# Output projection in fp16 parts, and a last sequence with a share of POOL's and ACT's work on DVE

**Profile.** How to read it: one execution, slowest core, us unless ns; L and a number is a source line. 1 busy time by engine, 2 the same in 40 slices (tenths; PEclk the granted TensorE clock), 3 DMA queues, 4 the chain that set the end, 5 groups by cost and what they waited for, 6 DMA issues and landing times.

```text
span 849.7 us, 26950 instructions
## 1 busy us (share of the span) xinstructions
PE 741.8 (87%) x11394; PEld 544.4 (64%) x11394; DVE 702.6 (83%) x1198; ACT 531.7 (63%) x625; POOL 389.1 (46%) x306
## 2 busy tenths in 40 slices
PE   0067977999999999977799999999999999999993
PEld 0066967999999999976455555554555555555441
DVE  6896654778788778888678999999999999999885
ACT  2392755887888788775446555566555665556661
POOL 0341212222322232235268766686667866677641
PEclk9998897999999999987999999999999999999997
DMA  8993776999999998793100111101111011100001
GB/s 336 347 254 103 179 162 150 212 218 229 225 227 219 231 224 175 169 224 108 50 0 2 50 50 50 50 0 49 49 49 38 11 49 49 49 29 21 25 25 50
DMA packets 55368, 100.69 MB, mean 119 GB/s; under 512 B 5664, under 2 KB 41376, under 8 KB 53280
## 3 DMA queue, kind: packets, MB, share of 16 engines
q1 hardware_dynamic: 53952, 97.94, 45.4%
q10 hardware_dynamic: 1376, 2.23, 0.7%
HBM read 89.92 MB, written 27.01 MB: 138 GB/s over the span
## 4 chain that ended last, share of the span: by engine, by line
PE 45%; DVE 25%; POOL 16%; issue 9%; ACT 2%; DMA 2%; SPq 0%; POOLq 0%; DVEq 0%; ACTq 0%
PE ps L696 17%; PE ps L682 15%; POOL arena L629 14%; DVE arena L1196 7%; PE ps L815 6%; PE ps L822 5%; DVE u_maxima L924 2%; DVE arena L1193 2%; DVE arena L1153 2%; PE ps L793 2%; DVE arena L1178 2%; DVE arena L1172 2%; DVE arena L978 1%; DMA arena<-in_wv_n 1%; POOL arena L636 1%
## 5 line engine op out<-in xcount | busy, mean ns | idle before, releaser
L682 PE MATMUL ps<-arena 128*128 128x96 f16 x3072 | 142.1, 210 | 61.8 <-DVE arena L978 49.6
L696 PE MATMUL ps<-arena 128*128 128x64 f16 (+3 forms) x6144 | 174.2, 183 | 18.8 <-issue 10.5
L629 POOL TENSOR_TENSOR arena<-arena 128x512 f16<-128x512 f32 x128 | 178.9, 1429 | 14.9 <-ACT arena L516 14.4
L696 PEld LDWEIGHTS ps<-arena 128*128 128x128 f16 x6144 | 171.8, 98 | 19.9 <-issue 15.8
L682 PEld LDWEIGHTS ps<-arena 128*128 128x128 f16 x3072 | 137.4, 100 | 64.2 <-issue 56.5
L822 PE MATMUL ps<-arena 128*128 128x512 f16 x768 | 173.2, 379 | 2.9 <-POOL arena L629 2.9
L815 PE MATMUL ps<-arena 128*128 128x512 f16 x768 | 170.8, 379 | 2.5 <-DVE arena L1178 1.6
L593 POOL TENSOR_TENSOR arena<-arena 128x512 f16<-128x512 f32 x32 | 40.9, 1279 | 241.2 <-ACT arena L459 241.2
L1185 DVE TENSOR_TENSOR arena<-arena 128x512 f32<-128x512 f32 x128 | 137.7, 1128 | 10.8 <-POOL arena L629 9.0
L512 ACT ACTIVATE arena<-ps,read_factor 128x512 f32<-128x512 f32 x128 | 88.0, 687 | 76.7 <-PE ps L815 59.6
L822 PEld LDWEIGHTS ps<-arena 128*128 128x128 f16 x768 | 74.0, 98 | 90.5 <-POOL arena L629 9.6
(11 more groups left out here) (109 smaller groups left out, 748.3 us busy)
## 6 DMA issues: line engine op xcount, KB each, us to landing
arena<-kpad_dram SPq DMA_DIRECT2D x192, 256.0 KB, 5.7
kpad_dram<-ksplit_dram SPq DMA_DIRECT2D x64, 256.0 KB, 6.1
qy<-in_uT SPq DMA_DIRECT2D x8, 1024.0 KB, 17.1
arena<-in_u SPq DMA_DIRECT2D x16, 512.0 KB, 4.2
out<-arena SPq DMA_DIRECT2D x16, 512.0 KB, 3.0
arena<-in_k SPq DMA_DIRECT2D x2, 512.0 KB, 5.1
ksplit_dram<-arena ACTq DMA_DIRECT2D x2, 512.0 KB, 3.9
arena<-in_wfT SPq DMA_DIRECT2D x1, 1024.0 KB, 8.6
```

Source lines behind the costliest of these rows:

```text
L629: nc.gpsimd.tensor_tensor(h16[:, 1, f], h_square[:, f % 4], h16[:, 0, f], ALU.subtract).then_inc(h_lo, 1)
L682: last = nc.tensor.matmul(o, u16[:, x, t, tok:tok + P], wcur[:, w, t], start=(k == 0), stop=(k == 3 * DT - 1))
L696: last = nc.tensor.matmul(out[:, ch * COL + delta * B:(ch + 1) * COL], taps(c, tp)[:, delta * P:(delta + 1) * P], data[:, xp, ch * COL:ch ...
```

**Old kernel.**

| what | value |
|---|---|
| time, median of 3 runs | 851.9 us (851.12 to 853.2) |
| the profiled execution: its time, its span | 852.12 us, 849.7 us |
| granted TensorE clock, mean | 0.965 |
| busy: PE, DVE, ACT, POOL | 741.8, 702.6, 531.7, 389.1 us |
| first phase, start of conv1 of one group to that of the next, by the timeline (303.29 and 312.55) | 9.26 us |
| first phase, one reduction over 128x2048 fp32 on DVE (two in 4.59 us) | 2.3 us |
| last groups of the first phase: wait of ACT for DVE ahead of the copy at 381.80 | 1.72 us |
| one sequence: first relu on ACT | 576.25 us |
| same sequence: POOL starts the root for the next one | 580.10 us |
| same stretch: transposes, 8 in fp32 and 8 in bf16 | 1.04 us, 0.61 us |
| chain that ended last: PE, DVE, POOL | 45%, 25%, 16% |

**Task.**

```python
q, k, v = u @ Wq.T + bq, u @ Wk.T + bk, u @ Wv.T + bv
kv = causal_conv(k, k_kernel, k_D) * v
y = causal_conv(kv, ssm_kernel, D) * q
x = layernorm(u + y @ Wo.T + bo)
h = square(relu(x @ W_fc.T))
z = h @ W_proj.T                    # 256 -> 1024 -> 256
mem = 0
for _ in range(5):
    reset = mem > 1
    mem = 0.9 * mem + z - reset
    spikes += (mem > 1)
out = layernorm(x + spikes / 5)
```

**Modification.** Sequences 2 to 15 project y in fp16: the maxima of y (by group, in the first phase) and of Wo give scales that are powers of two; ACT scales y of a sequence in place and rounds it to `y16[:, 0]`, POOL makes the remainder `y16[:, 1]`; PE turns both parts in fp16 and makes three products with the two parts of Wo; the first sum takes the scale back. Sequences 0 and 1 keep the fp32 product. In the last sequence DVE makes the remainders 1, 3, 5 and 7 of h, POOL the others, and ACT and DVE make two quarters each of the last normalisation. In the start of the second phase the remainders of the weights, the root of sequence 0 and one gather change places. The declarations of the semaphores and the wait of the last store for DVE (`out_dve`) are left out below.

```diff
@@ -94,14 +96,15 @@
...
         ident = sb("ident", [P, P], F32)
-        ident16 = sb("ident16", [P, P], BF16)
+        ident16 = sb("ident16", [P, P], F16)
         part_max = sb("part_max", [P, 16], F32)
...
         u_max = sb("u_max", [P, 1], F32)
+        y_maxima = sb("y_maxima", [P, NG], F32)
         data_max = sb("data_max", [P, 4], F32)
-        w_scale = sb("w_scale", [P, 6], F32)
-        w_unscale = sb("w_unscale", [P, 6], F32)
+        w_scale = sb("w_scale", [P, 8], F32)
+        w_unscale = sb("w_unscale", [P, 8], F32)
         d_scale = sb("d_scale", [P, 3], F32)
@@ -169,9 +172,12 @@
...
         relu_h = part(16, F32, "p (r n) -> p r n", r=FT)
-        spike_count = part(2, BF16)
+        spike_count = part(2, F16)
         x2 = part(4, F32, "p (i n) -> p i n", i=NI)
         out_buf = part(8, F32, "p (r i n) -> p r i n", r=2, i=NI)
+        y16 = part(4, F16, "p (a i n) -> p a i n", a=2, i=NI)
+        wo16 = part(2, F16, "p (a t n) -> p a t n", a=2, t=DT)
+        yT16 = yT.rearrange("p t n -> p (t n)").bitcast(F16).rearrange("p (a t n) -> p a t n", a=2, t=DT)
         bn_parts = part(0.25, F32)[:, 0:48].rearrange("p (s i n) -> p s i n", s=2, i=NI)
@@ -184,6 +190,7 @@
...
         PT = ps[:, 0:2, :]
+        PT16 = PT.rearrange("p a n -> p (a n)").bitcast(F16).rearrange("p (a t n) -> p a t n", a=2, t=DT)
         PW = ps[:, 2:4, :]
@@ -492,11 +504,11 @@
...
-            def norm(half, i, r):
+            def norm(half, i, r, parts=range(NI)):
...
                 act.wait_ge((shift1_ready, shift2_ready)[half], i + 1)
-                for j in range(NI):
+                for j in parts:
                     last = nc.scalar.activation(dst[:, j], src[:, j], ACT.Identity, bias=neg_mean[:, half, j:j + 1],
@@ -516,6 +528,12 @@
...
             HI_LAG = 3
+
+            def split_y(i, r):
+                act.wait_ge(y_seq_ready, i)
+                nc.scalar.activation(y_seq[:, r], y_seq[:, r], ACT.Copy, scale=w_scale[:, sY:sY + 1]).then_inc(y_scaled, 1)
+                act.wait_ge(y_scaled, i - 1)
+                nc.scalar.activation(y16[:, 0], y_seq[:, r], ACT.Copy).then_inc(y_hi, 1)
@@ -538,6 +556,8 @@
...
                     norm(1, i - 1, 1 - r)
+                if not (isinstance(i, int) and i + 3 >= B):
+                    split_y(i + 3, 1 - r)
@@ -548,6 +568,9 @@
...
             x_turn(0, 0)
+            act.wait_ge(scales4, 1)
+            split_y(2, 0)
+            nc.scalar.activation(wo16[:, 0], wo, ACT.Copy, scale=w_scale[:, sO:sO + 1]).then_inc(o_hi, 1)
             body(0, 0, 2)
@@ -558,7 +581,7 @@
...
             act.wait_ge(stored[1], 16 * (B // 2 - 1))
-            norm(1, B - 1, 1)
+            norm(1, B - 1, 1, range(0, 2))
@@ -618,6 +641,10 @@
...
+            def split_y(i, r):
+                pool.wait_ge(y_hi, i - 1)
+                nc.gpsimd.tensor_tensor(y16[:, 1], y_seq[:, r], y16[:, 0], ALU.subtract).then_inc(y_lo, 1)
+
             def add_bo(i, r, nth):
@@ -641,14 +668,15 @@
...
             gather(1, 1)
+            root(0, 0)
             gather(2, 0)
-            root(0, 0)
+            split_y(2, 0)
...
                     root(0, i + 1)
-                for f in range(FT):
+                for f in range(FT) if left else range(0, FT, 2):
                     h_part(i, f)
@@ -773,14 +802,23 @@
...
             def turn_y(i, r):
-                if isinstance(i, int) and i == 0:
-                    pe.wait_ge(y_first_ready, 2)
-                else:
-                    pe.wait_ge(y_seq_ready, i)
-                if not isinstance(i, int) or i >= 2:
-                    pe.wait_ge(x_lo, i - 1)
-                    pe.wait_ge(x_hi, i - 1)
-                turn(y_seq[:, r], y_turned)
+                if isinstance(i, int) and i < 2:
+                    if i == 0:
+                        pe.wait_ge(y_first_ready, 2)
+                    else:
+                        pe.wait_ge(y_seq_ready, i)
+                    turn(y_seq[:, r], y_turned)
+                    return
+                pe.wait_ge(y_hi, i - 1)
+                pe.wait_ge(y_lo, i - 1)
+                pe.wait_ge(x_lo, i - 1)
+                pe.wait_ge(x_hi, i - 1)
+                for x in range(2):
+                    for j in range(NI):
+                        for t in range(DT):
+                            last = nc.tensor.transpose(PT16[:, x, t, j * P:(j + 1) * P], y16[:, x, j, t * P:(t + 1) * P],
+                                                       ident16[:, :])
+                last.then_inc(y_turned, 1)
@@ -789,9 +827,15 @@
...
                 for j in parts:
-                    for t in range(DT):
-                        last = nc.tensor.matmul(PW[:, j // 2, (j % 2) * D:(j % 2 + 1) * D], yT[:, t, j * P:(j + 1) * P],
-                                                wo[:, t], start=(t == 0), stop=(t == DT - 1))
+                    o = PW[:, j // 2, (j % 2) * D:(j % 2 + 1) * D]
+                    if isinstance(i, int) and i < 2:
+                        for t in range(DT):
+                            last = nc.tensor.matmul(o, yT[:, t, j * P:(j + 1) * P], wo[:, t], start=(t == 0), stop=(t == DT - 1))
+                    else:
+                        for t in range(DT):
+                            for x, w in ((0, 0), (0, 1), (1, 0)):
+                                last = nc.tensor.matmul(o, yT16[:, x, t, j * P:(j + 1) * P], wo16[:, w, t],
+                                                        start=(t == 0 and x == 0 and w == 0), stop=(t == DT - 1 and x == 1))
                     if isinstance(i, int) and i == 0:
@@ -834,7 +878,13 @@
...
                 for f in range(FT):
-                    pe.wait_ge(h_lo, i * FT + f + 1)
+                    if isinstance(i, int) and i == B - 1:
+                        if f % 2:
+                            pe.wait_ge(h_lo_dve, f // 2 + 1)
+                        else:
+                            pe.wait_ge(h_lo, i * FT + f // 2 + 1)
+                    else:
+                        pe.wait_ge(h_lo, i * FT + f + 1)
                     last = down_part(0, f, 1, 0, False, f == FT - 1)
@@ -878,13 +928,18 @@
...
             project_out(0)
+            pe.wait_ge(part_max3_done, 1)
+            nc.tensor.transpose(ps[0:2, 6, 0:P], part_max[:, cO:cO + 2], ident[:, :]).then_inc(turned3, 1)
             turn_y(1, 1)
+            pe.wait_ge(spread3, 1)
+            nc.tensor.transpose(ps[:, 7, 0:2], spread_max[0:2, :], ident[0:2, 0:2]).then_inc(all_max3_done, 1)
             project_out(1, range(0, 3))
...
             body(0, 0, 2)
+            pe.wait_ge(o_lo, 1)
             with pe.Fori(0, B // 2 - 2) as pair:
@@ -1090,6 +1145,11 @@
...
+            def y_max(n, groups=1):
+                dve.wait_ge(y_ready, n + groups)
+                nc.vector.tensor_reduce(y_maxima[:, n:n + 1], qy[:, n * GC:(n + groups) * GC], AX.X, ALU.max,
+                                        apply_absolute_value=True).then_inc(y_max_done, 1)
+
             def step(s, base, more, chunk, first=False):
@@ -1101,6 +1161,8 @@
...
                     times_q((s - 1) % PAIR, g - 1)
+                if g >= 2:
+                    y_max(g - 2)
                 windows2(g)
@@ -1140,9 +1202,11 @@
...
             last.then_inc(scales3, 1)
-            dve.wait_ge(f_hi, 1)
-            nc.vector.scalar_tensor_tensor(wf16[:, 1], wf_st, w_scale[:, cF:cF + 1], wf16[:, 0],
-                                           ALU.mult, ALU.subtract).then_inc(f_lo, 1)
+            y_max(NG - 2, 2)
+            dve.wait_ge(ld_wo, 32)
+            max_abs(part_max[:, cO:cO + 1], wo)
+            dve.wait_ge(y_max_done, NG - 1)
+            nc.vector.tensor_reduce(part_max[:, cY:cY + 1], y_maxima[:, 0:NG - 1], AX.X, ALU.max).then_inc(part_max3_done, 1)
@@ -1169,8 +1233,15 @@
...
                     dve.wait_ge(x1_ready, i)
-                nc.vector.tensor_tensor(sum1.rearrange("p i n -> p (i n)"), PW.rearrange("p a n -> p (a n)"),
-                                        u_bo[:, r].rearrange("p i n -> p (i n)"), ALU.add).then_inc(sum1_ready, 1)
+                dst, product, rest = (sum1.rearrange("p i n -> p (i n)"), PW.rearrange("p a n -> p (a n)"),
+                                      u_bo[:, r].rearrange("p i n -> p (i n)"))
+                if isinstance(i, int) and i == 1:
+                    nc.vector.tensor_tensor(dst, product, rest, ALU.add).then_inc(sum1_ready, 1)
+                else:
+                    if isinstance(i, int) and i == 2:
+                        dve.wait_ge(scales4, 1)
+                    nc.vector.scalar_tensor_tensor(dst, product, read_factor[:, 5:6], rest, ALU.mult, ALU.add
+                                                   ).then_inc(sum1_ready, 1)
                 norm_factors(0, i, sum1)
@@ -1178,9 +1249,18 @@
...
+            def h_part(i, f):
+                dve.wait_ge(h_hi, i * FT + f + 1)
+                nc.vector.tensor_tensor(h16[:, 1, f], h_square[:, f % 4], h16[:, 0, f], ALU.subtract).then_inc(h_lo_dve, 1)
+
```

(40 more changed lines are left out.)

**Estimate beforehand.** The prediction took the chain of DVE and POOL to bound the sequences, so PE's gain would be lost. Loop, start and last sequence summed as 851.9 + 1.0 + 0.5 - 1.2 = 852.2 us, range 848.5 to 856.5 us.

**After the run.** New time over old: 1.0065, so slower.

The change makes the kernel slower: 857.77 us (median of 6, 855.47 to 859.75) against 852.34 us (6 runs), a ratio of 1.0065 with a 95% interval of 1.0046 to 1.0084. In a second series on another occasion it was 858.17 us against 853.12 us, 1.0063 (1.0042 to 1.0085). So it costs about 5 us.

What follows compares the result with a forecast made beforehand.

Steps and rivals of the forecast that it cites:

- The loop: Sixteen sequences: DVE and POOL's chain does not hold PE's saving of about 0.8 us; 0 to 0.15 us more each, about +1 us.
- one step of its working: In the loop, ACT's two added passes move the first relu from 576.25 to about 576.5 us; PE stalls, losing its gain.
- The first phase: Before the sequences: maximum of y costs about 0.6 us of DVE per group, +1 us, half returned by the reordered start.
- The start of the second phase: Before the sequences: the reordered start gives back half of the +1 us that the maximum of y costs.
- The same term: Before the sequences: +1 us for the maximum of y, half given back by the reordered start; +0.5 in the sum.
- The last sequence: Last sequence: faster remainders give at most about 0.2 us, halving the last normalisation of 2.07 us gives 1.0 us; -1.2 in sum.
- The other outcome: Loop: DVE and POOL yield with PE, half of 0.8 us per sequence comes through, about 846.5 us; chance of faster 0.20.

**Why the prediction was wrong.**

The forecast was 852.2 us, no change to speak of, with a range of 848.5 to 856.5 us; measured were 857.77 us against 852.34 us. The main cause is the start of the second phase. There the new kernel lets engines stand at waits with ready work behind them. In the traces the time from POOL's root for sequence 0 to its first remainder of h grew from 13.93 us to 22.81 us (21.17 us in a second trace), while everything behind it stayed as long as it was, within 0.3 us. With the start put in another order and all of the new work kept, that stretch was 13.92 us and the kernel took 849.84 us, about 8 us less than the changed one.

- **The loop: right in substance.** The prediction said that the chain of DVE and POOL sets the period, that PE's saving of about 0.8 us per sequence has nobody to go to, and that the period grows by 0 to 0.15 us, +1 us in all. PE saved 0.84 us per projection (3.62 to 2.78 us), and the stretch of the loop, from the first remainder of sequence 0 to the end of those of sequence 14, went from 384.28 us to 384.08 us. The +1 us did not come, and one step of its working was too large: the first relu was to come about 0.25 us later, but stood 9.61 us behind the last remainder products, against 9.59 us before. PE waited 0.41 us for it, half of what it had saved, and waited the rest away at POOL's last remainder (0.46 us against 0.19 us). With the splitting of y left out of the loop (and so y of sequences 3 to 15 out of the result) the kernel took 858.35 us against 858.17 us, and the loop 384.27 us: the added work on ACT and POOL neither costs time there nor hides a gain. That DVE and POOL set the period was not tried by shortening their chain. POOL's subtraction took 2.13 us, less than the 2.8 us assumed.
- **The first phase: no net cost seen, its size open.** The maxima of y were put at 0.6 us per group (0.67 us measured) and +1 us in all, half of it returned by the new order of the start. The last times-q of the phase started 2.6 us later (DVE at 394.93 us instead of 392.36 us), but in the traces of the other kernels with the same first phase it started anywhere from 392.40 to 394.99 us. The root of sequence 0 came at 408.21 us, against 408.50 us: W_fc's remainder (2.35 us on DVE) no longer stood ahead of the first sums.
- **The start of the second phase: the step that failed.** The same term, "+1 us, of which the reordered start gives back half", gave the new order of the start a gain of 0.5 us and no cost, without following the queues of PE, DVE and POOL up to POOL's first remainder. From the root of sequence 0 to there it measured +8.9 us (+7.2 us in the second trace). Three things make it up. First, PE waits 4.95 us for the maxima of y and Wo with twelve ready products behind the wait, and the turn of x behind those; the products then took 5.49 us (4.26 us in the second trace, 4.51 us before). Moving them ahead of the wait alone gave 3.1 us (858.17 to 855.1 us); in the traces the stretch gave 1.9 us of that, and the rest came ahead of everything that was moved. Second, POOL's gather of sequence 2 now starts just ahead of DVE's small operation on the mean, which takes 1.85 us instead of 0.16 us; with the gather back ahead of the root too, the turn of x came 3.70 us behind the root, where it came 5.42 us behind it with the products moved alone. Third, DVE makes the remainders of W_proj and Wo (2.34 and 2.62 us) ahead of the first sum of sequence 1, on which POOL's next root hangs: that sum started 4.8 us later behind the split of x than before (5.94 us against 1.14 us). Against this, the way from that sum to POOL's first remainder got 1.8 us shorter, mostly by a slack of 1.59 us that POOL had there before. The second and third were priced from these rows, not by a run of their own; all three undone together gave about 8 us (849.84 us, a ratio of 0.9972 to before, where the changed kernel had 1.0063). A first try that moved the twelve products, put W_proj's remainder ahead of the split of x and Wo's behind the squares gave nothing beyond the move of the products (855.88 us), since PE then stood 3.20 us and began `up` at the lower clock, a granted clock of 0.50. Where the remainder stands matters, not only that it leaves the one chain.
- **The last sequence: half right.** -1.2 us was expected: 1.0 us from the halved normalisation, 0.2 us from faster remainders. The normalisation itself gave it (2.07 to 1.09 us). The remainders cost 0.8 us: DVE makes its four ahead of the sum and moments of sequence 14 (the last two, 2.24 us, directly ahead), so these end later, and the first comparison of the last sequence with them: 24.79 us behind the start of the last stretch, against 23.99 us with the remainders on POOL. With the remainders back on POOL the last stretch fell from 42.90 to 42.18 us. The sum was -0.1 us instead of -1.2 us.

The other outcome that the prediction worked out was a faster kernel, in which half of PE's 0.8 us per sequence comes through; the way in which it became slower was named nowhere. Its 846.5 us is 852.2 us less fourteen times 0.4 us, and so keeps the +1.0 us that this outcome replaces; without it the sum is 845.6 us. The loop showed nothing of that gain.

Why the medians differ by 5 us and the traces by 7 to 8 us is only partly settled. The one trace of before is short for its kernel (849.7 us, where twenty later executions have a median span of 851.0 us). The trace of 858.0 us is of the slowest of six runs, and between the two traces of the changed kernel the start alone differs by 1.6 us: the same twelve products took 5.49 us in one and 4.26 us in the other, as the clock rose earlier: the granted clock was 0.50 up to 418 us in the first, and back at 1.00 by 415.5 us in the second. Where the faster runs gained was not seen, as they have no trace.

**What to carry to other kernels.**

When a change adds a setup step, follow every engine's queue through the start up to the first item of the loop. There a wait held back all that stood behind it on its engine, ready or not (twelve products behind 4.95 us), and nothing in the loop behind gave the time back. A busy engine is not by that the one that sets the time: PE was 99% busy in the loop and had 10 us taken away, and the loop stayed as long as it was. Work that is moved to another engine should not stand ahead of what the others wait for there: four remainders moved to DVE cost 0.8 us, for the sum and moments of the sequence before stood behind them. In the start, putting the remainders of the weights behind the sum was part of the order that gave 8 us back; in the last sequence no such order was tried.

**What the runs showed of the hardware.**

A tiny operation can carry a large wait inside its busy time. DVE's product over 128x4 takes 0.16 us by itself, and 1.85 us when POOL's copy of 1024 elements started 0.06 us ahead of it: it ends as that copy ends (411.43 and 411.41 us). The same is seen the other way round: POOL's subtraction for y took 3.30 us where it started 1.0 us into DVE's remainder of W_proj, and 2.13 us in the loop. The Trainium skill, "SBUF — State Buffer", section "SBUF: two separate sides", says that DVE and GpSimd share a port pair by an exclusive lock, taken also by a DVE operation with two SBUF inputs against a GpSimd operation that reads SBUF, and that the loser blocks for the whole instruction. By that rule, the trace agrees for the 128x4 product.

PE's clock made a wait cost more than its length. After 4.95 us without work the twelve fp32 products ran at a granted clock of 0.50 (1.2 GHz) and took 5.49 us, instead of the 2.86 us that they took at 1.00 (2.4 GHz) in the kernel with the start put in another order. In the second trace, where the clock was back at 1.00 before they ended, they took 4.26 us. The kernel before paid this too: after a wait of 4.05 us they took 4.51 us there.
